# A recurrent cell and the layers behind it run as one stage, half of the time axis per turn

### Which function is being tuned?

```python
def step(h, xt):                       # layer 0: 256 steps in time, for all batches at once
    cat = jnp.concatenate([xt, h], axis=-1)
    ff1 = jnp.tanh(cat @ ff1_w.T + ff1_b)
    ff2 = jnp.tanh(cat @ ff2_w.T + ff2_b)
    t_i = jax.nn.sigmoid((cat @ ta_w.T + ta_b) * TIME_DELTA + (cat @ tb_w.T + tb_b))
    h_new = ff1 * (1.0 - t_i) + t_i * ff2
    return (h_new, h_new)
h_last, cfc_seq = jax.lax.scan(step, h0, jnp.swapaxes(ssm_out, 0, 1))
layer_out = x + cfc_out @ out_w.T + out_b
```

### Which lines change?

`l0_cell` becomes `cell_stream`, a third stream ("2") beside streams 0 and 1 of the new stage `cell_to_router`, in one block without a barrier between. A stream of the layers now holds four batches, and its turn is one half of the time axis (128 tokens of each of the four). The programs' order is given by new `ORDER` strings, in which "w" is one filler matmul; the layers' first half stands between the cell's steps 128 to 255, and its second half behind the last step. Helpers yield after single operations (`fine`). The scans run in pieces of 128 columns; ScalarE keeps their last columns of the first half as starting values of the second. The bias rows and the kept input `u` come into the bank by a ScalarE copy in place of matmuls. The first half's sum over the 16 states is taken in matmuls of 128 columns, the second half's in matmuls of 512, as before. The decay rows (`abar`) are no longer built. The two later stages have new order strings and the same operations.

```diff
 ORDER = {
-    "l0_to_router": {
+    "cell_to_router": {
...
         "tensor": (
+            "22201wwwwww2wwwwww222222wwwwww2wwwwww2wwwwww2wwwwww2wwwwww2wwwwww2wwwwww2wwwwww2wwwwww2wwwwww2wwwwww"
...
+            "2wwwwww2wwwwww2wwwwww2wwwwww2wwwwww2wwwwww2wwwwww2wwwwww2wwwwww2ww021020021121www2wwwwww2wwwwww2wwww"
+            "ww2wwwwww2wwwwww2wwwwww2wwwwww2wwwwww2wwwwww2wwww020002wwwwww2002111210w20121121www2wwwwww2wwwwww2ww"
+            "wwww2wwwwww2wwwwww2wwwwww2ww00200ww2ww0w20020www2w0wwwww2002111w210w21121120021002002002002002002002"
+            "0021121121121121121121121121121121021121121121121020020020020020020020020020020020020020020020020020"
+            "02002002002012102002012112112112112112112112112112112112112112000201w2000201w211210w2www121121www2ww"
+            "wwww2wwwwww2wwwwww2wwwwww2wwwwww2wwwwww2wwwwww2wwwwww2wwwwww211121wwww2111211ww2wwwwww2wwwwww2wwwwww"
...
-def in_order(parts, order):
+def in_order(parts, order, idle=None):
 
     for c in order:
-        next(parts[int(c)], None)
+        if c == "w":
+            idle()
+        else:
+            next(parts[int(c)], None)
     assert all(next(p, "over") == "over" for p in parts)
 
...
-        self.abar = sb("abar_rows", NS, GC)
+        self.work = sb("scan_work_then_expert_weights", NS, GC)
+        self.bias_rows = sb("output_biases", 2, 128)
...
+            A(m.bias_rows[:, 0, :], into_bank[:, 2 * P + 2:3 * P + 2], ACT.Copy)
+            A(m.bias_rows[:, 1, :], dft_banks[2][:, P:2 * P], ACT.Copy)
...
-def l0_cell(nc, m):
+def cell_stream(nc, m, ctx):
...
+    def idle():
+        nc.tensor.matmul(warm[:, 0:WARM_N], still[:, 0:P], still[:, 0:WARM_N], start=True, stop=True)
...
+        for t in range(1, S):
+            c = (t % BT) * 2 * B
+            bank, h = banks[t // BT % 2], m.mixed[:, (t - 1) * B:t * B]
+            yield
+            if t == 1 or t % BT == 0:
+                pe.wait_ge(seeded, t // BT + 1)
+            pe.wait_ge(mixed_ready, t)
+            nc.tensor.matmul(bank[:, c:c + B], m.ffH[:, :], h, start=False, stop=True, skip_group_check=True)
+            nc.tensor.matmul(bank[:, c + B:c + 2 * B], m.gateH[:, :], h, start=False, stop=True,
+                             skip_group_check=True).then_inc(sums_ready, 1)
+            if 4 <= t < 8:
+                ahead(2 + (t - 4) // 2, t % 2)
...
+            elif t == 39:
+                act.wait_ge(coef_ready, 1)
+            elif 40 <= t < 40 + NS:
+                n = t - 40
+                A(m.diag[:, n, :], m.W("ident"), ACT.Copy, scale=coef[:, 0, n:n + 1]).then_inc(diag_ready, 1)
...
+            elif 40 <= t < 40 + GROUPS:
+                tiles = slice((t - 40) * GT, (t - 39) * GT)
+                v.tensor_tensor(m.u[:, tiles, :], m.u[:, tiles, :],
+                                m.bias_rows[:, 0, :].unsqueeze(1).broadcast_to([P, GT, D]), ALU.add).then_inc(u_ready, 1)
...
+    return dict(sync=sync, idle=idle, tensor=tensor, gpsimd=gpsimd, scalar=scalar, vector=vector, banks=bulk,
+                mixed_ready=mixed_ready, u_ready=u_ready, diag_ready=diag_ready)
...
         for j in range(GT):
+            if self.fine and j:
+                yield
             last = v.scalar_tensor_tensor(out=out(j), in0=src(j), scalar=self.w[:, 2 + buf, j:j + 1], in1=base(j),
                                           op0=ALU.mult, op1=ALU.add)
...
-def run_streams(nc, phase, stage):
+def run_streams(nc, phase, stage, extra=None):
 
     with ExitStack() as ctx:
         ctx.callback(nc.all_engine_barrier)
-        streams = [phase(ctx, n) for n in range(STREAMS)]
+        streams = [extra(ctx)] if extra else []
+        streams = [phase(ctx, n, *streams) for n in range(STREAMS)] + streams
         block = ctx.enter_context(nc.Block())
 
...
-                in_order([all_turns(stream, name, eng) for stream in streams], ORDER[stage][name])
+                in_order([all_turns(stream, name, eng) for stream in streams], ORDER[stage][name], streams[-1].get("idle"))
...
+def cell_to_router(nc, m):
+
+
+    NT = GT * P
+
+    def stream(ctx, n, cell):
+        rows_bank, turn_bank = cell["banks"][2 * n:2 * n + 2]
+        mixed_ready, u_ready, diag_ready = cell["mixed_ready"], cell["u_ready"], cell["diag_ready"]
         sb = lambda name, *shape: ctx.enter_context(nc.sbuf_tensor(f"{name}{n}", [P, *shape], F32))
-        norms = Norms(nc, ctx, m, f"mid{n}", 6)
-        cellT, xT, xin, ssmT = sb("cellT", GC), sb("mid_xT", GC), sb("ssm_in", GC), sb("ssmT", GC)
-        states, k8 = sb("scan_states", 4, GC), sb("router_work", 8, GT, E)
-        picked = sb("router_picked", GT, E)
...
+        place = lambda half: slice(2 * GT * n + half, 2 * GT * (n + 1), 2)
+        tile = lambda half, j: 2 * (GT * n + j) + half
+        cols = lambda j: slice(j * P, (j + 1) * P)
...
+        def scalar(act, half):
+            A = nc.scalar.activation
+            yield
+            act.wait_ge(u_ready, GROUPS)
+            A(rows_bank[:, :].rearrange("p (j d) -> p j d", j=GT), m.u[:, place(half), :], ACT.Copy)
+            yield
+            act.wait_ge(mixed_ready, (half + 1) * S // 2)
+            A(cellT.rearrange("p (b t) -> p b t", b=GT),
+              m.mixed[:, :].rearrange("p (t b) -> p b t", b=B)[:, GT * n:GT * (n + 1), half * P:(half + 1) * P], ACT.Copy)\
+                .then_inc(seeded_rows, 1)
+            ps, scale = Stage(act, xT_ps, 3, half), Stage(act, norms.scale_ready, 3, half)
+            scans = Stage(act, scanned, GT * NS, half)
             for i in range(3):
-                yield from norms.scaled(scale, norms.kept if i < 2 else lambda j: m.x[:, g * GT + j, :])
+                yield from norms.scaled(scale, norms.kept if i < 2 else lambda j: m.x[:, tile(half, j), :])
+                if i == 0:
+                    yield
+                    A(rows_bank[:, :].rearrange("p (j d) -> p j d", j=GT),
+                      m.bias_rows[:, 1, :].unsqueeze(1).broadcast_to([P, GT, D]), ACT.Copy).then_inc(seeded_rows, 1)
                 yield from ps.wait()
-                nc.scalar.activation(xT[:, :], banks[1][:, :], ACT.Copy).then_inc(xT_ready, 1)
+                A(xT, turn_bank[:, :], ACT.Copy).then_inc(xT_ready, 1)
                 if i == 1:
-                    yield from Stage(act, xin_ps, 1, turn).wait()
-                    nc.scalar.activation(xin[:, :], banks[2][:, :], ACT.Copy).then_inc(xin_ready, 1)
-            nc.scalar.activation(m.routed[:, ds(g * GT, GT), 0:D], norms.xn[:, :, :], ACT.Copy).then_inc(gated, 1)
-            yield from Stage(act, exp_arg, 1, turn).wait()
-            nc.scalar.activation(k8[:, 7], k8[:, 6], ACT.Exp).then_inc(exp_ready, 1)
-
-        def tensor(pe, turn):
-            one = m.row("one")[:, 0:P]
-            xn, xt = Stage(pe, norms.xn_ready, 6, turn), Stage(pe, xT_ready, 3, turn)
-
-            yield from Stage(pe, cell_ready, 1, turn).wait()
-            g = turn * STREAMS + n
-            rows_out(nc, banks[0], (one, m.row("out_b")), [(cellT, m.outW[:, :])])
+                    yield from Stage(act, xin_ps, 1, half).wait()
+                    A(xin, turn_bank[:, :], ACT.Copy).then_inc(xin_ready, 1)
+                    for k in range(NS if half == 0 else 0):
+                        yield from scans.wait(GT)
+                        A(carry[:, k, :], states[:, k % 4, :].rearrange("p (j t) -> p j t", j=GT)[:, :, P - 1], ACT.Copy)\
+                            .then_inc(carried, 1)
...
+            yield from seeds.wait()
+            yield from by_tile(added(cellT, m.outW[:, :]), rows_ready)
+            yield from xn.wait(2)
+            yield from by_tile(turned, xT_ps)
+            yield from xt.wait()
+            seeds.k += 1
+            seeds.again()
+            yield from by_tile(added(xT, m.freq[:, :]), rows_ready)
+            yield from xn.wait(2)
+            yield from by_tile(turned, xT_ps)
+
+            yield from xt.wait()
+            yield from by_tile(lambda j: mm(turn_bank[:, cols(j)], m.W("WinT"), xT[:, cols(j)], start=(j == 0), stop=True,
+                                            skip_group_check=True), xin_ps)
+            yield from Stage(pe, xin_ready, 1, half).wait()
+            pe.wait_ge(diag_ready, NS)
+            sc = Stage(pe, scanned, GT * NS, half)
+            for i in range(NS):
+                used = scan_used if i < NS - 1 else ssm_ps
+                if half == 0:
+                    for j in range(GT):
+                        yield from sc.wait()
+                        ins = mm(rows_bank[:, cols(j)], m.diag[:, i, :], states[:, i % 4, cols(j)],
+                                 start=(i == 0 and j == 0), stop=(i == NS - 1), skip_group_check=True)
+                else:
+                    yield from sc.wait(GT)
+                    ins = mm(rows_bank[:, :], m.diag[:, i, :], states[:, i % 4, :], start=(i == 0), stop=(i == NS - 1))
+                ins.then_inc(used, 1)
+            yield from Stage(pe, ssm_ready, 1, half).wait()
```

(118 more changed lines are left out.)

366 lines of the change are left out of this document (151 added, 215 removed).

### What did one profiled run look like?

The page is one execution under the profiler, slowest core; times in us unless marked ns, Lnnn a source line. Parts: engine busy times, 40 slices in busy tenths (PEclk is TensorE's granted clock), DMA queues, the critical chain, the costliest instruction groups (busy, mean ns, idle before and its releaser), DMA issues. The chain is left out here.

```text
span 1134.2 us, 12680 instructions
## 1 busy us (share of the span) xinstructions
PE 846.7 (75%) x4706; PEld 606.3 (53%) x4706; DVE 551.6 (49%) x1892; ACT 293.6 (26%) x799; POOL 176.9 (16%) x193
## 2 busy tenths in 40 slices
PE   3399999999997886783168617648659985899953
PEld 1178888888884334322136504525436752576622
DVE  3511221111114896896742235465534487756486
ACT  3234211111111102101012217216222344331440
POOL 3110000000002112110047820120111201201011
PEclk9599999999996796795569959558669987878685
DMA  5030000000000000004102330000000000000000
GB/s 228 0 97 1 1 1 1 1 1 1 1 1 1 0 0 20 0 1 138 49 23 36 31 78 1 0 1 1 0 1 1 1 1 0 1 19 0 1 1 19
DMA packets 20880, 21.59 MB, mean 19 GB/s; under 512 B 1481, under 2 KB 17385, under 8 KB 20561
## 3 DMA queue, kind: packets, MB, share of 16 engines
q1 hardware_dynamic: 17106, 18.17, 4.7%
q0 software_dynamic: 3712, 2.61, 1.9%
HBM read 14.65 MB, written 6.12 MB: 18 GB/s over the span
## 5 line engine op out<-in xcount | busy, mean ns | idle before, releaser
L542 PE MATMUL warm_bank<-warm_operand 128*128 128x272 bf16 x1506 | 214.6, 278 | 0.0
L542 PEld LDWEIGHTS warm_bank<-warm_operand 128*128 128x128 bf16 x1506 | 149.0, 111 | 19.0
L601 DVE SCALAR_TENSOR_TENSOR cell_outputs<-cell_tanh 128x8 f32<-128x8 f32 x256 | 43.0, 168 | 228.2 <-ACT cell_tanh L574 228.2
L574 ACT ACTIVATE cell_tanh<-cell_bank 128x16 f32<-128x16 f32 x256 | 47.1, 184 | 214.9 <-PE cell_bank L536 214.1
L536 PE MATMUL cell_bank<-cell_outputs,gate_rec 128*128 128x8 f32 x510 | 93.8, 256 | 0.0
L650 POOL TENSOR_TENSOR mid_scales<-mid_scales,full_params 128x4 f32<-128x4 f32 x24 | 27.1, 1129 | 424.3 <-DVE mid_scales L327 424.3
L535 PEld LDWEIGHTS cell_bank<-cell_outputs,ff_rec 128*128 128x128 f32 x510 | 76.2, 188 | 17.6 <-DVE cell_outputs L601 1.4
L535 PE MATMUL cell_bank<-cell_outputs,ff_rec 128*128 128x8 f32 x510 | 81.0, 231 | 0.0
L710 PE MATMUL l_bank<-full_params,l_xn 128*128 128x128 f32 x64 | 16.4, 411 | 82.6 <-ACT l_xn L694 82.6
L536 PEld LDWEIGHTS cell_bank<-cell_outputs,gate_rec 128*128 128x128 f32 x510 | 77.4, 192 | 0.0
L851 PE MATMUL mid_bank<-scan_states,cb_diagonals 128*128 128x512 f32 x128 | 69.9, 656 | 7.3 <-DVE scan_states L888 7.0
(11 more groups left out here) (416 smaller groups left out, 1543.7 us busy)
## 6 DMA issues: line engine op xcount, KB each, us to landing
abar_rows<-in_W_dram SPq DMA_DIRECT2D x2, 2048.0 KB, 11.0
full_params<-in_full_params_dram SPq DMA_DIRECT2D x1, 3299.0 KB, 14.0
expert_sums<-moe_sum SPq DMA_DIRECT2D x2, 1024.0 KB, 5.4
spread_params<-in_spread_params_dram SPq DMA_DIRECT2D x1, 1156.0 KB, 13.9
token_rows<-routed_rows SPq DMA_DIRECT2D x4, 272.0 KB, 2.4
moe_sum<-expert_sums SPq DMA_DIRECT2D x4, 256.0 KB, 4.4
_normed_then_moe_sum_odd<-expert_sums SPq DMA_DIRECT2D x4, 256.0 KB, 4.7
out_dram<-residual SPq DMA_DIRECT2D x4, 256.0 KB, 2.3
```

Of the source, the lines that this page charges most:

```text
L542: nc.tensor.matmul(warm[:, 0:WARM_N], still[:, 0:P], still[:, 0:WARM_N], start=True, stop=True)
L574: A(act_out[:, t % 2, :], banks[t // BT % 2][:, c:c + 2 * B], ACT.Tanh).then_inc(tanh_ready, 1)
L601: v.scalar_tensor_tensor(out=m.mixed[:, t * B:(t + 1) * B], in0=act_out[:, t % 2, B:2 * B], scalar=1.0, in1=act_out[:, t % 2, 0:B], op0=AL ...
```

### How long did it take before?

| | before |
|---|---|
| median of 3 runs | 1134.29 us |
| the profiled execution's own time | 1136.02 us |
| its span | 1134.2 us |
| mean granted TensorE clock, share of full | 0.805 |
| PE busy | 846.7 us (75%) |
| VectorE (DVE) busy | 551.6 us (49%) |
| ScalarE (ACT) busy | 293.6 us (26%) |
| GpSimd (POOL) busy | 176.9 us (16%) |

### Did it help?

The kernel now needs 6.3% less time.

| | before | after |
|---|---|---|
| median | 1136.26 us (5 runs, 1132.40 to 1141.43) | 1063.57 us (5 runs, 1062.67 to 1072.09) |
| the profiled execution's own time | 1136.02 us | 1072.09 us |
| its span | 1134.2 us | 1070.3 us |
| mean granted TensorE clock | 0.805 | 0.797 |
| end of the cell (start of its last tanh) | 340.8 us | 369.1 us |

The ratio is 0.937, with a 95% interval of 0.934 to 0.940. The profiled execution of the changed kernel is the longest of its five, 8.5 us over their median; what its trace says of sizes is to be read with that.

What follows compares the result with a forecast made beforehand. The prediction took the cell as the bound, with the second turn behind it. Its sum was 1134.3 - 84.8 - 1.5 - 4 + 6 + 17 = 1067; it said 1066 us, range 1046 to 1090.

Steps and rivals of the forecast that it cites:

- Main cause: Layers up to the router: their first turn goes into gaps of cell steps 128 to 255, taking off 84.8 us.
- It fits: VectorE in cell steps 128 to 255: some 70 us of first-turn work against 116.7 us idle in 140.2 us.
- The cell's growth: Cell steps delayed by three VectorE operations or a matmul waiting for a scan: 12% of 140 us, 17 us added.
- the exchange: TensorE in cell steps 128 to 255: full, but mostly with filler that the new work replaces; no separate cost added.
- The turn left behind the cell: Second turn stays behind the cell: 84.8, 1.5 and 4 us taken off, 6 us added for scans in four pieces.
- the second turn: Layers up to the router: 84.8 us between the starts of the two turns, taken off.
- the barrier: The barrier's wait, about 1.5 us, taken off.
- bias matmuls: Ahead of the first norms: 2 x 1.1 us and more for each stream, of which 4 us counted on the path.
- scans cut in four: The tail's 32 scans of 1.2 us: fixed part paid four times, 0.2 us more each, 6 us added.
- The strongest other way: Layers' waits on GpSimd or ScalarE stop the recurrence: 0.75 us in each of 128 steps, about 1145 us; slower given 0.03.

### Why the prediction held, and which of its steps did not

The forecast was 1066 us (1046 to 1090) for a measured 1063.57 us. Both the direction and the size held, on a sum in which two terms were wrong in kind or size.

**Main cause: right.** The prediction said that the layers' first turn fits into the idle time of the cell's second half and that a turn vanishes from behind the cell. With all the layers' work put back behind the cell, and six fillers in each step again, the kernel took 1150.4 us instead of 1063.6 us, the cell ended at 340.7 us instead of 369.1 us, and the layers behind it took 205.2 us instead of 103.8 us. So the overlap takes 101.4 us from behind the cell, the cell gives 28.4 us of them back, and this is the whole cause of the gain; another 8 us between these two traces lie in the later stages, whose spread is told below. Without the overlap the new form, in the order made for it, is 1% slower than the kernel before (1.010 times its time, 1.005 to 1.015).

**It fits, and costs the recurrence nothing in VectorE: more right than foreseen.** The prediction counted 17 us for cell steps delayed by three VectorE operations or by a matmul that waits for a scan. The trace shows such steps, three scans and four matmul passes each, at 1.09 us, as before; the 74 steps with all the first half's scans lost 0.2 us together.

**The cell's growth: the step that failed.** The cell did grow, by 28.3 us in one trace and 17.1 us in another with the same program in it, and 17 us had been forecast. The cause named was wrong, and that the number is near is luck. TensorE's granted clock fell from 1.00 to 0.50 (2.4 to 1.2 GHz) in two stretches, though TensorE was busy nearly all the time, and a step that took 1.09 us took 2.03 us there with six fillers in it. 27.1 of the 28.3 us lie in these stretches. The first of them stands in all three traces that have the transposes and no further fillers. It is absent in the three others with the overlap, two with ordinary matmuls in the transposes' places and one with fillers beside the transposes. With ordinary matmuls there the kernel took 1057.7 us; with fillers added around the router's small matmuls as well, the second stretch was gone too, only the last three steps ran at 0.50, the cell grew by 5.3 us and the kernel took 1051.9 us. The prediction said "TensorE is full there, but most of what fills it is filler that the new work replaces" and took the exchange as free. It was not: what filled TensorE in place of the fillers did not always keep the clock at 1.00. Whether the kind of the operations or their amount decides is not shown: an ordinary matmul has two passes for a transpose's one, and fillers beside the transposes kept the clock up too.

The Trainium skill, "TensorE: Matmul & The Clock Gate", Part 1 (The HAM clock gate) has the low level follow upon idling; here the clock fell with TensorE busy 3.91 of 4 us, so busy time as the profile counts it was not enough to foresee it, and the measurement decides. The levels of the gate agree with that section, a half and a full one: stretches at 0.50 and at 1.00 are what the rows show.

**The turn left behind the cell: right in sum, its terms partly off.** The prediction took off 84.8 us for the second turn, 1.5 us for the barrier and 4 us for bias matmuls, and added 6 us for scans cut in four: 84.3 us less from the cell's end to the experts. Measured was 186.9 to 103.8 us, 83.1 us less. Within it the scans were under-sized: four pieces of a state took 1.52 us (48.5 us for 32 states) against 1.13 us (72.5 us for 64), so they added 12 us to the turn and not 6. Since the sum held, other parts of the new form must have given about 5 us more than I took; which ones is not shown, and that they cancelled the scans is luck.

**The later stages: left out of the sum.** They were 9.2 us shorter in the first pair of traces. With their old order strings put back the kernel took 1071.5 us, whose interval overlaps that of the changed kernel, and the same stages took anything from 597 to 607 us in five traces with the new strings. Whether the strings give some 4 us stays open. In the changed kernel's own trace these 9.2 us nearly cancel the 11.3 us by which the cell grew more than forecast.

**The strongest other way** (waits on GpSimd or ScalarE that stop the recurrence, 1145 us) did not come: such waits would have had to cost 0.75 us in each of 128 steps, and no step at a clock of 1.00 took longer than 1.45 us between step 128 and the fall at 321 us; the 74 steps to that fall lost 0.2 us together.

### What carries over to other kernels?

A recurrence in which each step waits for the one before leaves gaps on the engines, and independent work cut into pieces that fit a gap is nearly free there: here the turn behind the cell shrank by 101.4 us, and the 74 steps at full clock that carried the scans lost 0.2 us. But fillers that keep TensorE's clock up are part of the design: when real work takes their places, look at the granted clock step by step, not at TensorE's busy share, and try fillers in the steps ahead of a fall. Where a term of a forecast is "small delays", ask which engine's speed it assumes.

### What did the runs show of the hardware?

- The granted clock fell with TensorE busy 3.91 of the preceding 4 us. Transposes with one filler or none beside them stood in those 4 us, and the last ended about 1.6 us before the fall. It held at 1.00 for 81 us in which most steps had no fillers but four fp32 passes of 128 columns (the sum over the states) in their places, and fell again right behind a step with three transposes. With ordinary matmuls in the transposes' places, that second fall came 1.3 us behind the router's matmuls of 8 columns.
- It did not come back at once when six fillers stood in each step again: in the changed kernel's trace the steps from 241 to 248 held them and ran at 0.50, where other low stretches with such steps behind them (its own first, and those of three other runs inside the cell) ended after 13 to 18 us. What ends one was not found.
- Fillers cost more at the low clock: six bf16 fillers take 0.85 us in a step at 1.00 and 1.52 us at 0.50, and a slow step is 2.03 us with them and 1.50 us without.
- A scan of 128 columns takes 0.40 us with a constant start and 0.45 us with the start value read from memory; one of 512 columns took 1.20 us. Back to back, three of 128 columns took 1.05 us.
